# Layer norms of later batches moved into the attention loop, first loads on two queues, buffer waits of the second mixture at first use

## The edit

The norms of batches 2 to 7 are no longer made ahead of the first softmax: pass i of VectorE's loop makes those of batch i+2 between the copies of the transposed attention and the outputs, and the last pass, which has none, is written out behind the loop. The first context, the biases and the gains are loaded from ScalarE's queue in place of SyncE's, ScalarE runs a square root on a constant ahead of its first use of one, and batch 0 is projected in the order keys, queries. In the second mixture TensorE waits for the scaled tiles ahead of the third tile's `down`, and VectorE for the stored ones ahead of the first write of `Y`.

```diff
--- before.py
+++ after.py
@@ -310,10 +310,7 @@
             for q, (lo, hi) in enumerate(PARTS):
                 sp.dma_start(X[:, lo:hi, :], x_v[:, lo:hi, :]).then_inc(x_in[q], 16)
                 if q == 0:
-                    sp.dma_start(gain_in[:], gains.to_broadcast([P, 4])).then_inc(w_in, 16)
                     sp.dma_start(W[:], w_qkv).then_inc(w_in, 16)
-                    sp.dma_start(WB[:], b_qkv).then_inc(w_in, 16)
-                    sp.dma_start(C, context(0)).then_inc(ctx_in, 16)
             sp.dma_start(gate0_sb[:], gate0).then_inc(routing_in, 16)
             sp.dma_start(gate1_sb[:], gate1).then_inc(routing_in, 16)
             sp.wait_ge(const_ok, 4)
@@ -588,16 +585,20 @@
                 act.activation(rstd[k][:, lo:hi, :], mv[k][:, lo:hi, 1:2], ACT.Sqrt,
                                bias=eps_t[:, 0:1]).then_inc(std_ok[k], 1)
 
+            act.dma_start(C, ctx[bass.ds(0, 1), :, :].rearrange("a (j p) l -> p (a j) l", p=P)).then_inc(ctx_in, 16)
+            act.dma_start(WB[:], b_qkv).then_inc(w_in, 16)
+            act.dma_start(gain_in[:], gains.to_broadcast([P, 4])).then_inc(w_in, 16)
             act.wait_ge(const_ok, 2)
+            act.activation(negmax4[:, 0:1], eps_t[:], ACT.Sqrt)
             roots(0, *PARTS[0], PARTS[0][1])
             act.wait_ge(w_in, 48)
             act.activation(gain[:], gain_in[:], ACT.Tanh).then_inc(gain_ok, 1)
             act.wait_ge(gain_ok, 1)
             act.activation(vbg[:], WB[:, 2, :], ACT.Copy, scale=gain[:, 0:1]).then_inc(vbias_ok, 1)
 
-            def project(n):
-                for j in range(4):
-                    act.wait_ge(qk_mm, at(n, 4, j + 1))
+            def project(n, order=range(4)):
+                for k, j in enumerate(order):
+                    act.wait_ge(qk_mm, at(n, 4, k + 1))
                     dst, b = (qT, 0) if j < 2 else (kT, 1)
                     act.activation(dst[:, j % 2, :], bank[j][:], ACT.Identity,
                                    bias=WB[:, b, j % 2:j % 2 + 1]).then_inc(act_attn1, 1)
@@ -614,7 +615,7 @@
                     act.activation(attn[:, j, :], bank[4 + j][:], ACT.Exp, bias=negmax[:, j:j + 1],
                                    accum_out=sumexp[:, j:j + 1]).then_inc(act_attn1, 1)
 
-            project(0)
+            project(0, (2, 3, 0, 1))
             roots(0, PARTS[0][1], T, T)
             values(0)
             exps(0)
@@ -785,9 +786,10 @@
             def project(n, parts=range(4)):
 
                 pe.wait_ge(ctx_in, at(n, 16, 16))
-                pe.wait_ge(xl_ready, at(n, 2, 2))
                 for j in parts:
                     w, e = j // 2, j % 2
+                    if j == 0:
+                        pe.wait_ge(xl_ready, at(n, 2, 2))
                     for d in range(TB):
                         rhs = XL[:, bass.ds(n * TB + d, 1), :] if w == 0 else C[:, d, :]
                         mm = pe.matmul(bank[j][:], W[:, w, d, e * P:(e + 1) * P], rhs,
@@ -985,7 +987,7 @@
                     mm = pe.transpose(bank[2][0:size, k * P:(k + 1) * P], hm[:, k * size:(k + 1) * size], ident[:])
                 mm.then_inc(M["ht_mm"], 1)
 
-            def experts(M, m, wu, wd, width, size, gmax):
+            def experts(M, m, wu, wd, width, size, gmax, banks_free=None):
                 pe.sem_inc(M["up_mm"], 1)
                 pe.sem_inc(M["down_mm"], 1)
                 quads = quads_of(pe, m, gmax)
@@ -1024,6 +1026,8 @@
                 tr(1, 16)
                 hidden_transposes(M, 1, size)
                 up(1, e[1])
+                if banks_free:
+                    banks_free()
                 for b in range(2, 4):
                     tile(b, b, 16, e)
                 with pe.Fori(1, quads) as i:
@@ -1130,8 +1134,7 @@
             shared_down(2)
             shared_down(3)
             pe.wait_ge(table_ok[1], 1)
-            pe.wait_ge(MS["scaled"], T)
-            experts(M1, 1, w1_sb, w2_sb, F1, P, G1)
+            experts(M1, 1, w1_sb, w2_sb, F1, P, G1, lambda: pe.wait_ge(MS["scaled"], T))
 
 
         @block.vector
@@ -1159,6 +1162,10 @@
                 dve.tensor_scalar(dst, X[:, bass.ds(t, 1), :], mv[k][:, bass.ds(t, 1), 0:1], rstd[k][:, bass.ds(t, 1), 0:1],
                                   ALU.subtract, ALU.mult).then_inc(done, 1)
 
+
+            def norm0(n):
+                for j in range(TB):
+                    norm(0, XL[:, bass.ds(n * TB + j, 1), :], n * TB + j, xl_ready)
 
             for n, parts in ((1, range(1)), (2, range(1, len(PARTS)))):
                 lo, hi = PARTS[parts[0]][0], PARTS[parts[-1]][1]
@@ -1169,8 +1176,7 @@
                 moments(0, lo, hi)
                 inverse(0, lo, hi, n)
                 dve.wait_ge(mv_ok[0], hi)
-                for t in range(lo, hi):
-                    norm(0, XL[:, t:t + 1, :], t, xl_ready)
+                norm0(n - 1)
 
             def softmax(n):
                 def scale(j):
@@ -1208,12 +1214,19 @@
                 tile_stats(k, n * TB + d)
 
             softmax(0)
-            with dve.Fori(0, NB - 1) as i:
+
+            def next_batch(i, ahead):
                 attn_out(i)
+                if ahead:
+                    norm0(i + 2)
                 outputs(i)
                 softmax(i + 1)
                 for d in range(TB):
                     row_stats(1, i, d, dve_attn1, at(i, 6, 6 + 5 + d))
+
+            with dve.Fori(0, NB - 2) as i:
+                next_batch(i, True)
+            next_batch(NB - 2, False)
             attn_out(NB - 1)
 
 
@@ -1407,7 +1420,7 @@
                 dve.tensor_copy(hT[0:size, 0:2, :],
                                 bank[2][0:size, 0:2 * P].rearrange("p (k q) -> p k q", k=2)).then_inc(M["ht_ready"], 1)
 
-            def experts(M, m, gmax, size, middle, weighted, n_e, needs_expert):
+            def experts(M, m, gmax, size, middle, weighted, n_e, needs_expert, outputs_gone=()):
                 quads = quads_of(dve, m, gmax)
                 gath, scat = gathered(M), scattered(M)
 
@@ -1435,6 +1448,9 @@
                         weights((b + 1) % 4, e[b + 1], ahead)
                     hidden_out(M, g + 1, size)
                     if not first:
+                        if free is None:
+                            for s in outputs_gone:
+                                dve.wait_ge(s, 16 * T // 2)
                         y(g - 1, (b - 1) % 4, e[b - 1], free)
 
                 def entering(g):
@@ -1576,9 +1592,7 @@
 
             dve.wait_ge(biases_in, 32)
             dve.wait_ge(lists_ok, 2)
-            for b in range(2):
-                dve.wait_ge(out_stored[b], 16 * T // 2)
-            experts(M1, 1, G1, P, middle1, weighted1, E1, True)
+            experts(M1, 1, G1, P, middle1, weighted1, E1, True, out_stored)
 
 
 # ---- launch: one core; numpy only lays the arrays out ----
```

## The computation

```
def attention(X1, X2, QW, Qb, KW, Kb, VW, Vb):      # X1, X2: 8 x 256 x 512
    q = einsum('ndl,ed->nle', X1, QW) + Qb
    k = einsum('ndl,ed->nle', X2, KW) + Kb
    v = einsum('ndl,ed->nle', X2, VW) + Vb
    attn = softmax(einsum('nqd,nkd->nqk', q, k), axis=-1)
    return swapaxes(einsum('nqk,nkd->nqd', attn, v), -1, -2)

x = x + tanh(g_xattn[0]) * attention(layernorm(x), ctx, QW, Qb, KW, Kb, VW, Vb)
x = x + tanh(g_ffn[0]) * mixture_of_32(layernorm(x))
x = x + tanh(g_xattn[1]) * masked_attention(layernorm(x), ctx)
x = x + tanh(g_ffn[1]) * (mixture_of_8(layernorm(x)) + shared(layernorm(x)))
```

## Baseline

| | before |
|---|---|
| median of 3 runs | 1203.97 us (1203.34 to 1209.07) |
| profiled execution, its own time | 1200.32 us |
| profiled execution, span | 1198.6 us |
| granted TensorE clock, mean | 0.936 |
| TensorE matmul busy | 1059.0 us (88%) |
| VectorE busy | 516.0 us (43%) |
| ScalarE busy | 287.6 us (24%) |
| GpSimd busy | 409.8 us (34%) |
| the chain that ended last | PE 79%, DVE 10%, DMA 4%, issue 3%, ACT 2% |

### Profiler output for the unedited kernel

How to read it: one execution, slowest core, us unless ns; L and a number is a source line. 1 busy time by engine, 2 the same in 40 slices (tenths; PEclk the granted TensorE clock), 3 DMA queues, 4 the chain that set the end, 5 groups by cost and what they waited for, 6 DMA issues and landing times.

```text
span 1198.6 us, 15913 instructions
## 1 busy us (share of the span) xinstructions
PE 1059.0 (88%) x3775; PEld 594.0 (50%) x3777; DVE 516.0 (43%) x1320; ACT 287.6 (24%) x636; POOL 409.8 (34%) x320
## 2 busy tenths in 40 slices
PE   6699999883197999999999999949989999899996
PEld 3355555441043555555555555536633444566663
DVE  5733444569962333333333333336651230344443
ACT  3122232231042222222222222224332221222221
POOL 2600000010001555555555555444260114355563
PEclk9799999996556999999999999969999999999998
DMA  9011001040001777888787777663222123477673
GB/s 292 1 43 62 35 35 35 18 158 1 9 0 44 168 178 187 185 189 213 166 208 183 189 165 188 145 238 106 88 106 105 38 106 128 95 163 160 135 146 56
DMA packets 60987, 142.75 MB, mean 119 GB/s; under 512 B 14871, under 2 KB 14999, under 8 KB 60448
## 3 DMA queue, kind: packets, MB, share of 16 engines
q0 software_dynamic: 25984, 51.56, 23.5%
q1 hardware_dynamic: 34976, 90.88, 22.2%
HBM read 105.63 MB, written 47.51 MB: 128 GB/s over the span
## 4 chain that ended last, share of the span: by engine, by line
PE 79%; DVE 10%; DMA 4%; issue 3%; ACT 2%; DVEq 1%; POOL 0%; SPq 0%; POOLq 0%; ACTq 0%
PE bank L1008 21%; PE bank L979 15%; PE bank L828 5%; PE bank L856 5%; PE bank L1111 5%; PE bank L1101 5%; PE bank L812 4%; PE bank L793 4%; PE bank L961 3%; PE bank L1054 3%; PE bank L1072 2%; PE bank L801 2%; PE bank L985 2%; PE bank L876 2%; DVE XL L1159 1%
## 5 line engine op out<-in xcount | busy, mean ns | idle before, releaser
L1008 PE MATMUL bank<-wbuf,XE 128*128 x640 | 221.9, 490 | 1.2 <-ACT XE L686 1.0
L979 PE MATMUL bank<-wbuf,hT 96*128 x320 | 150.7, 593 | 0.7 <-issue 0.7
L1008 PEld LDWEIGHTS bank<-wbuf,XE 128*128 128x128 f32 x640 | 116.2, 192 | 66.4 <-issue 3.6
L1407 DVE COPY hT<-bank 96x256 f32<-96x256 f32 (+1 forms) x116 | 48.8, 421 | 122.0 <-PE bank L985 122.0
L708 ACT ACTIVATE sg<-bank 128x192 f32<-128x192 f32 x80 | 26.5, 331 | 306.4 <-PE bank L1008 306.4
L513 POOL DMA_INDIRECT x_d<-Y,si x40 | 63.5, 1588 | 93.9 <-DVE Y L1465 48.1
L1462 DVE TENSOR_TENSOR hm<-bank,sg 128x192 f32<-128x192 f32 x80 | 28.6, 358 | 151.1 <-ACT sg L708 151.1
L513 POOL DMA_INDIRECT x_d<-XL,si x40 | 63.5, 1587 | 80.2 <-DMA x_d<-Y,si 30.8
L686 ACT ACTIVATE XE<-bank 128x512 f32<-128x512 f32 x116 | 68.8, 593 | 22.3 <-PE bank L856 13.9
L979 PEld LDWEIGHTS bank<-wbuf,hT 96*128 96x128 f32 x320 | 54.4, 190 | 39.7 <-issue 39.4
L1008 PE MATMUL bank<-cbuf,XE 128*128 x288 | 70.4, 388 | 2.4 <-ACT XE L686 2.4
(11 more groups left out here) (231 smaller groups left out, 1567.1 us busy)
## 6 DMA issues: line engine op xcount, KB each, us to landing
wbuf<-w_up SPq DMA_DIRECT2D x32, 768.0 KB, 4.8
wbuf<-w_down SPq DMA_DIRECT2D x32, 384.0 KB, 5.4
cbuf<-w SPq DMA_DIRECT2D x16, 512.0 KB, 4.9
qkv<-ctx SPq DMA_DIRECT2D x8, 512.0 KB, 3.6
x_d<-X SPq DMA_DIRECT2D x8, 512.0 KB, 2.8
rows_d<-XL SPq DMA_DIRECT2D x4, 1024.0 KB, 6.1
cbuf<-ctx_t SPq DMA_DIRECT2D x8, 512.0 KB, 4.1
cbuf<-ctx SPq DMA_DIRECT2D x8, 512.0 KB, 3.5
```

The source lines that it names most:

```text
L979: mm = pe.matmul(bank[3 + b][:], hT[0:size, k, :], wd(k), start=(k == 0), stop=(k == 1))
L1008: mm = pe.matmul(bank[1][:, 0:width], XE[:, c, :], place(wu, e, c), start=(c == 0), stop=(c == KC - 1))
```

## On the chip

Change in run time: -1.4%.

| | before | after |
|---|---|---|
| median of 4 runs | 1203.96 us (1203.34 to 1209.07) | 1188.44 us (1186.38 to 1189.85) |
| ratio, with 95% interval | | 0.9861 [0.9829, 0.9892] |
| profiled execution, its own time | 1200.32 us | 1189.42 us |
| span and mean granted clock | 1198.6 us, 0.936 | 1187.7 us, 0.936 |

The account below looks back on a forecast made before the run. VectorE's 14 norms ahead of the first softmax were taken to bound the attention's start, TensorE the chain from there. 12.6 + 1.7 + 1.0 + 1.5 = 16.8 us off 1203.97 us gives 1187.2 us, range 1183 to 1193.

Parts of the forecast that it names:

- 12.6 us of idle time: Start of the attention: TensorE's gap from 36.08 to 50.41 us goes, less 1.75 us for the sixteen transposes; 12.6 us off.
- clock term: Four matmuls behind TensorE's gap: 3.41 us against 1.72 us in the loop, so without the idle time another 1.7 us off.
- the norms in the loop and GpSimd's constants cost nothing: Attention loop: two norms, 1.00 to 2.2 us, fit VectorE's 4.09 us idle time; constants fit the sixth pass's slack.
- 1.0 us for an earlier start of TensorE: Kernel start: context on its own queue, earlier square-root table and key projection first may start TensorE about 1 us earlier.
- 1.5 us for the second mixture: Ahead of the second mixture: moving TensorE's and VectorE's waits removes about half of TensorE's 3.00 us standing, 1.5 us.

## Afterwards

### Why the prediction was right in its size and sign, and where its terms missed

The forecast was 1187.2 us (1183 to 1193); 1188.44 us was measured. Its sum was 16.8 us, the measured gain 15.5 us.

**Main cause: TensorE's idle time between the projections of batch 1 and the end of the first softmax is gone, 14.3 us with the slow matmuls behind it.** The prediction counted 12.6 us of idle time and 1.7 us for the lower clock of the four matmuls behind it. Measured were 12.67 us (50.41 to 37.74 us, where these matmuls begin) and 1.69 us (3.41 to 1.72 us). In the kernel before TensorE had finished three of the four projections of batch 1 at 36.08 us and began the fourth at 50.41 us; in the changed kernel it begins it at 37.74 us. The application of the attention behind them begins at 39.46 us against 53.83 us, 14.37 us earlier, and the last output of the attention at 227.04 us against 241.38 us, 14.34 us earlier. With the norms alone moved the kernel took 1192.2 us against 1203.4 us, and this output came at 226.47 us. That the attention gained just the 14.3 us of the forecast is in part luck, as the clock term below shows.

**What made the 14 norms long was GpSimd, not VectorE's work.** The prediction took the 15.14 us of the 14 norms ahead of the softmax as it read them, 1.08 us each; it said that GpSimd's adds ran beside them, but not that they were the cause. Two views of single instructions (durations in ns as minimum/median/maximum, first and last start) of the kernel before, in the stretch of its 14 norms, and one of the kernel that only held the adds back:

```profile
L1159 DVE TENSOR_SCALAR XL<-X,mv,rstd x14: 540/1256/1264, 25.4 to 39.3; 128x512 f32<-128x512 f32 x14
```

```profile
L468 POOL TENSOR_TENSOR X<-X,vbg x14: 1033/1137/1216, 26.2 to 41.4; 128x512 f32 x14
```

```profile
L1164 DVE TENSOR_SCALAR XL<-X,mv,rstd x14: 540/541/546, 25.4 to 31.3; 128x512 f32<-128x512 f32 x14
```

Each norm releases GpSimd's add of the value bias to the same tile, and the next norm runs beside it: 1256 ns in place of 541 ns. The first softmax was slow as well, 8.79 us: GpSimd's constants (42.40 to 49.39 us) ran beside it, and three of its four scalings took 1.40, 1.83 and 1.78 us, against 0.49 us without them. With the adds and the constants behind them held back and every norm still ahead of the softmax, the 14 norms took 6.48 us, the softmax 5.54 us and the kernel 1189.2 us against 1203.4 us. So two edits are each enough for most of the gain: this one, or moving the norms, which takes GpSimd's adds and constants into the loop with them. What moving the norms would give with the adds and constants left beside the softmax was not run. The Trainium skill, "SBUF — State Buffer", section "Who interferes with whom", states a mechanism that fits: VectorE in a two-port mode, which it says a `tensor_scalar` can enter, shares one pair of SBUF ports with GpSimd, and whichever issues first holds the pair for its whole instruction while the other blocks. The trace agrees in so far as a norm beside an add lasts about as long as the add (1256 and 1137 ns). It does not agree that one runs only while the other stands: 14 norms and 14 adds at their pace alone would then take 14 x (0.46 + 1.03) = 20.9 us, and the adds were done in 16.23 us. That the ports are the cause was not tested apart; the runs show that GpSimd's work is.

**The clock term held, and what it left out cancels by chance.** The term was 1.7 us for the four matmuls behind the idle time. Windows of the kernel before and of the changed one (start:end, length, busy us of PE, PEld, DVE, ACT, POOL with counts, granted clock, DMA share, GB/s):

```profile
30.00:36.00 6.00, 6.00 (x15) 2.38 (x13) 6.00 (x6) 0.00 (x0) 5.87 (x6) 1.00 0.00 0
36.00:42.00 6.00, 0.08 (x1) 0.00 (x0) 5.75 (x7) 0.82 (x3) 5.92 (x6) 0.68 0.00 0
42.00:46.00 4.00, 2.23 (x8) 1.43 (x8) 3.90 (x8) 1.95 (x5) 4.00 (x4) 0.50 0.00 0
...
50.00:54.00 4.00, 4.00 (x7) 1.89 (x7) 1.63 (x3) 0.14 (x1) 0.00 (x0) 0.50 0.02 4
```

```profile
36.00:42.00 6.00, 6.00 (x27) 3.60 (x26) 3.40 (x6) 1.38 (x2) 2.09 (x2) 1.00 0.01 4
```

With TensorE idle but for short transposes the granted clock fell from 1.00 (2.4 GHz) to 0.50 (1.2 GHz), and the four matmuls behind took 3.41 us; without the idle time they take 1.72 us at 1.00. The first application of the attention also fell from 7.60 us to 6.87 us, 0.7 us that the sum left out. With it the changed kernel was 15.1 us ahead where the last application begins (232.54 against 217.45 us). There 0.75 us went again: the last application, behind the stall at the last softmax, took 8.82 us before and 9.57 us after, with a granted clock of 0.72 and 0.50 in the 6 us around its start. This is not the change's doing: the kernel with only the norms moved took 8.82 us there, and the one with only the waits of the second mixture moved, whose attention is that of before, 10.01 us.

**Right: the norms in the loop and GpSimd's constants cost nothing.** The prediction counted on VectorE's 4.09 us of idle time ahead of the outputs. A pass takes 25.80 us before and after, and VectorE behind its two norms still waits 3.18 us for TensorE. The sixth pass, into which the constants moved, takes 25.81 us (165.00 to 190.81).

**Wrong: 1.0 us for an earlier start of TensorE.** The prediction expected it from the context on its own queue, the earlier square-root table and the keys projected first; no row stood behind the size. It was 0.13 us, 10.60 against 10.73 us, and two other kernels with the old loads began at 10.55 and 10.75 us, so no gain is shown. The context had landed near 5.8 us, the weights near 7.8 us and the biases near 8.1 us, but the projection also waits for the gains, and their load, now the last on ScalarE's queue, landed 8.62 us after its issue, at 10.50 us, and ended the wait; on the other queue, ahead of the weights, it had taken 4.3 us. A kernel with the gains loaded first was not run. The last part of `x` brought VectorE to its statistics 0.82 us earlier (19.20 against 20.02 us), which is not on the chain any more: TensorE's scores and projections end at 36 us either way. Of loads issued from two engines at once the Trainium skill, "DMA: Bandwidth & Descriptors", section "Issuing engines are not separate DMA queues", says that they save only the sequencer's time of issuing. The trace agrees for the bulk: the last part of `x` was issued 1.9 us earlier (3.1 against 5.0 us) and landed 0.8 us earlier.

**A little small: 1.5 us for the second mixture.** This was for the waits on the shared expert's last tiles, moved to their first use. With only these waits moved the kernel took 1201.3 us against 1203.4 us, ratio 0.9974 [0.996, 0.9988], about 2.1 us. TensorE's first up projection begins 2.67 us behind the shared expert in place of 4.66 us. In the changed kernel, as in this one, TensorE waits no longer for the last scaled tile and the register loads behind it but for SyncE, which counts the arrived weights only behind the store of the last output: scaling, add, store, count, in that order in the chain. With the waits alone put back into the changed kernel it took 1190.4 us, 1.9 us more than the changed kernel, though the two kernels' ranges overlap (1186.5 to 1193.8 against 1186.4 to 1189.9 us).

**What remains.** The attention's 14.34 us and the waits' 2.1 us make 16.4 us, against 15.5 us of the medians. Between the two, from the end of the attention to the end of the shared expert, the two profiles lose 0.8 us (14.34 to 13.53 us), and no single wait of TensorE there grew by more than 0.2 us. The kernel with only the norms moved is further off: its output of the attention came 14.9 us earlier, its median is 11.2 us lower, and its profile loses 2.8 us between the attention and the end of the shared expert. Norms alone and waits alone thus make 13.3 us of the 15.5; what carries the other 2 us is not shown. The second mixture itself varies: from the end of the shared expert to the end of the span it took 181.7 us before and 184.3 us in the changed kernel, but 186.3, 183.4 and 181.2 us in three kernels whose waits there are those of before, and 183.0 us with the waits alone moved. So one profile says nothing about a change of 2 us there, and this is why the two profiled executions differ by 10.9 us only; the repeated runs decide. What sets this variation was not tested, and so the hit within 1.3 us of 1187.2 us is in part luck: the 1.0 us that was not there and the 0.6 us by which the waits gave more are of the size of what stays unexplained.

### What to carry to other kernels

Where a row of instructions on VectorE runs at half its pace, ask what GpSimd does in the same microseconds and who released it; here holding that work back was worth about as much as moving the row itself. Work ahead of a pipelined loop can go into the loop as far as the engine idles there, and the idle time of the engine that bounds the loop is counted up to its first full-pace instruction, since the lower clock behind it goes as well. Loads moved to another queue bring the start no earlier when a small load that the same wait counts now lands last.

### What the runs showed of the hardware that was not expected

Fourteen normalizations of 128 x 512 fp32 on VectorE took 15.14 us beside GpSimd's adds, each on a tile just normalized, and 6.48 us without them (medians 1256 and 541 ns), while the adds themselves took 1137 ns beside the norms and 1033 ns at the shortest. Scalings of 128 x 512 fp32 on VectorE took up to 1.83 us beside GpSimd's `iota` instructions, which read no tile, and 0.49 us without them. A load of four values per partition took 8.62 us from issue to landing behind two others on ScalarE's queue, while the bulk loads ran, and 4.3 us as the second on SyncE's.
